# The attention tail in two parts: routing one pipeline step later, with a new order of all engines

### What does this kernel compute?

```python
def xattn(x, cond):                       # x 32x112x512, cond 32x375x512
    q = _qdq(x) @ _qdq(wq).T + bq
    k, v = split(cond @ wkv.T + bkv)
    attn = softmax(einsum('bnhd,bmhd->bhnm', q, k) / sqrt(32))
    o = einsum('bhnm,bmhd->bnhd', attn, v).reshape(B, N, C)
    return _qdq(o) @ _qdq(wp).T + bp
x = x + xattn(_layernorm(x), ctx_2048)
h = _layernorm(x)
xn = w_norm * h * rsqrt(mean(h * h) + 1e-6)
probs = softmax(xn @ w_router)            # 32 experts
w_topk, sel = top_k(probs, 4)
pos = rank of each (row, choice) among those of its expert; valid = pos < 256
out = sum over choices of w_topk * valid * expert(xn)   # silu(x @ w_gate) * (x @ w_up) @ w_down
out = x + h + out + sigmoid(xn @ w_shared_gate) * shared(xn)
```

### What was edited?

The tail is split in two. The first part (o, oqT, wp, residual, norm, xn, base) stays one step behind attend. The second, called route (transposes of xn, logits, top 4, slots, scatter), runs two steps behind, so that a step also holds route(b - 2), and one more step, of route alone, stands at the end. The lists of all four engines are reordered, the stores of the two parts are issued separately, the route turns count on a semaphore of their own, xn waits until TensorE has transposed the xn before, and steps 1 and 2 stand outside of the loop. The operations themselves are the same.

```diff
-            "tensor": ["ctx0", "ctx1", "o", "ctx2", "ctx3", "S0", "k2", "v0", "T0", "oqT", "S1", "T1", "wp", "T2",
-                       "k3", "S2", "T3", "PV0", "T4", "v1", "T5", "xnT", "S3", "T6", "logits", "v2", "T7", "PV1",
-                       "T8", "xqT", "k0", "pos", "T9", "q", "T10", "PV2", "T11", "k1", "qT", "PV3"],
-            "vector": ["o_sums", "ctx0", "ctx1", "o", "ctx2", "ctx3", "M0", "M1", "o_top", "o_scale", "o_inv", "k2",
-                       "LN", "M2", "M3", "wp", "x1", "ln_mv", "x1_stats", "x1_mv", "M4", "h", "M5", "xn", "k3",
-                       "x_norm", "x_top", "logits", "x_scale", "M6", "r_sum", "x_inv", "r_probs", "r_top", "r_id",
-                       "r_expert", "r_chosen", "r_mask", "M7", "p_pick", "p_slot", "p_valid", "p_row", "k0",
-                       "p_drop1", "q", "p_drop2", "p_drop3", "p_int", "k1", "qT", "p_next"],
-            "scalar": ["ctx0", "ctx1", "ctx2", "ctx3", "E0", "k2", "E1", "v0", "T0", "oqT", "T1", "E2", "E3", "T2",
-                       "k3", "T3", "E4", "rms", "E5", "T4", "PV0", "T5", "xnT", "T6", "v1", "logits", "v2", "T7",
-                       "E6", "E7", "PV1", "T8", "xqT", "k0", "T9", "T10", "T11", "PV2", "k1", "qT", "PV3"],
-            "gpsimd": ["o", "o_int", "x_res", "ln_mv", "x1_mv", "rms", "x_int", "base", "q", "scatter"],
+            "tensor": ["ctx0", "o", "ctx1", "S0", "ctx2", "xnT", "ctx3", "logits", "v1", "T0", "S1", "pos", "T1",
+                       "v0", "T2", "k3", "T3", "S2", "PV0", "T4", "k2", "T5", "k0", "T6", "oqT", "S3", "T7", "xqT",
+                       "wp", "T8", "v2", "T9", "PV1", "q", "T10", "k1", "T11", "PV2", "qT", "PV3"],
+            "vector": ["o_sums", "ctx0", "o", "ctx1", "M0", "ctx2", "ctx3", "M1", "logits", "LN", "r_sum", "r_probs",
+                       "r_top", "r_id", "r_expert", "ln_mv", "r_chosen", "r_mask", "o_top", "p_pick", "o_scale", "M2",
+                       "p_slot", "M3", "o_inv", "k3", "x_norm", "M4", "x_top", "p_valid", "p_row", "x_scale",
+                       "p_drop1", "x_inv", "p_drop2", "M5", "k2", "M6", "k0", "M7", "wp", "x1", "p_drop3", "x1_stats",
+                       "p_int", "x1_mv", "h", "q", "xn", "p_next", "k1", "qT"],
+            "scalar": ["ctx0", "ctx1", "ctx2", "xnT", "ctx3", "E0", "logits", "E1", "T0", "T1", "v1", "E2", "E3",
+                       "v0", "T2", "k3", "T3", "T4", "E4", "k2", "T5", "E5", "PV0", "T6", "oqT", "k0", "T7", "xqT",
+                       "E6", "T8", "E7", "v2", "T9", "PV1", "rms", "T10", "k1", "T11", "PV2", "qT", "PV3"],
+            "gpsimd": ["o", "o_int", "x_res", "ln_mv", "x_int", "x1_mv", "base", "q", "rms", "scatter"],
...
-        TAIL_TURNS = ["o", "oqT", "wp", "xnT", "logits", "pos"]
-        NTT = len(TAIL_TURNS)
+        TAIL_TURNS, ROUTE_TURNS = ["o", "oqT", "wp"], ["xnT", "logits", "pos"]
+        ROUTE = set(ROUTE_TURNS) | {"r_sum", "r_probs", "r_top", "r_id", "r_expert", "r_chosen", "r_mask", "p_pick", "p_slot", "p_valid",
+                                    "p_row", "p_drop1", "p_drop2", "p_drop3", "p_int", "p_next", "scatter"}
...
-        TAIL_BANK = [n for n in ORDER["tensor"] if n in TAIL_TURNS or n[:2] == "PV"]
+        TAIL_BANK = [n for n in ORDER["tensor"] if n not in PREP_TURNS and n[0] not in "ST"]
+        SHIFT = {"prep": 1, "attend": 0, "tail": -1, "route": -2}
+
+        def kind(name):
+            return "prep" if name in PREP else "attend" if name in ATTEND else "route" if name in ROUTE else "tail"
 
         def steps(eng, order, stage, tail_bank_free=None):
 
 
             def step(s, k, parts):
                 for name in order:
-                    if name in PREP:
-                        if "prep" in parts:
-                            stage(name, s + 1, 1 - k)
-                    elif name in ATTEND:
-                        if "attend" in parts:
-                            if tail_bank_free and name in TAIL_BANK:
-                                tail_bank_free(name, s, parts)
-                            stage(name, s, k)
-                    elif "tail" in parts:
+                    if kind(name) in parts:
                         if tail_bank_free and name in TAIL_BANK:
                             tail_bank_free(name, s, parts)
-                        stage(name, s - 1, 1 - k)
+                        shift = SHIFT[kind(name)]
+                        stage(name, s + shift, (k + shift) % 2)
             step(-1, 1, ("prep",))
             step(0, 0, ("prep", "attend"))
-            with eng.Fori(0, (B - 2) // 2) as i:
+            step(1, 1, ("prep", "attend", "tail"))
+            step(2, 0, ("prep", "attend", "tail", "route"))
+            with eng.Fori(0, (B - 4) // 2) as i:
                 for k in range(2):
-                    step(i * 2 + (1 + k), 1 - k, ("prep", "attend", "tail"))
-            step(B - 1, (B - 1) % 2, ("attend", "tail"))
-            step(B, B % 2, ("tail",))
+                    step(i * 2 + (3 + k), 1 - k, ("prep", "attend", "tail", "route"))
+            step(B - 1, (B - 1) % 2, ("attend", "tail", "route"))
+            step(B, B % 2, ("tail", "route"))
+            step(B + 1, (B + 1) % 2, ("route",))
...
         def v_ready(eng, b):
 
-            for m in range(KM):
-                bank, done, _ = turn(f"v{m}", b)
-                eng.wait_ge(prep_done[bank], done + 1)
+            vs = [t for t in TURNS if t[0] == "v"]
+            for bank in range(2):
+                of_bank = [t for t in vs if turn(t, b)[0] == bank]
+                if of_bank:
+                    eng.wait_ge(prep_done[bank], turn(of_bank[-1], b)[1] + 1)
 
         def tail_count(name, b):
-            return b * NTT + (TAIL_TURNS.index(name) + 1)
+            return b * len(TAIL_TURNS) + (TAIL_TURNS.index(name) + 1)
+
+        def route_count(name, b):
+            return b * len(ROUTE_TURNS) + (ROUTE_TURNS.index(name) + 1)
...
-                def store(b):
+                def store_rows(b):
                     rows = bass.ds(b * N, N)
                     settled(sp, base_ready, b + 1)
                     sp.dma_start(dr.base[rows, :], base[:, :]).then_inc(base_stored, 16)
                     settled(sp, xn_ready, b + 1)
                     sp.dma_start(dr.xn[rows, :], xn[:, :]).then_inc(xn_stored, 16)
+
+                def store_route(b):
+                    rows = bass.ds(b * N, N)
...
+                load(3)
+                load_residual(1)
+                store_rows(0)
+                with sp.Fori(1, B - 3) as i:
                     load(i + 3)
                     load_residual(i + 1)
-                    store(i)
+                    store_route(i - 1)
+                    store_rows(i)
                 for b in range(B - 3, B):
                     if b + 1 < B:
                         load_residual(b + 1)
-                    store(b)
+                    store_route(b - 1)
+                    store_rows(b)
+                store_route(B - 1)
...
+                        if not isinstance(b, int) or b > 0:
+                            dve.wait_ge(route_full, route_count("xnT", b - 1))
...
+                def bank_read(name, b):
+
+                    if isinstance(b, int):
+                        b = min(b, B - 1)
+                        if b < 0:
+                            return
                     if name[:2] == "PV":
-                        wait(pe, oT_ready, s * NG + (int(name[2]) + 1))
+                        pe.wait_ge(oT_ready, b * NG + (int(name[2]) + 1))
                     elif name == "o":
-                        wait(pe, o_scaled, s)
+                        pe.wait_ge(o_scaled, b + 1)
                     elif name == "oqT":
-                        wait(pe, oqT_ready, s)
+                        pe.wait_ge(oqT_ready, b + 1)
                     elif name == "wp":
-                        wait(pe, x1_step, s * 2 - 1)
+                        pe.wait_ge(x1_step, b * 2 + 1)
                     elif name == "xnT":
-                        wait(pe, xnT_ready, s)
+                        pe.wait_ge(xnT_ready, b + 1)
                     elif name == "logits":
-                        wait(pe, exps_ready, s)
+                        pe.wait_ge(exps_ready, b + 1)
                     else:
-                        wait(pe, pos_read, s)
+                        pe.wait_ge(pos_read, b + 1)
 
                 def tail_bank_free(name, s, parts):
 
-                    here = [n for n in TAIL_BANK if ("attend" if n[:2] == "PV" else "tail") in parts]
+                    here = [n for n in TAIL_BANK if kind(n) in parts]
                     at = here.index(name)
                     if at:
-                        bank_read(here[at - 1], s)
+                        bank_read(here[at - 1], s + SHIFT[kind(here[at - 1])])
                     else:
-                        tails = [n for n in TAIL_BANK if n[:2] != "PV"]
-                        bank_read(tails[-1], s - 1)
-                        bank_read(f"PV{NG - 1}", s - 1)
```

(26 more changed lines are left out.)

### What does the profiler show before the change?

How to read it: one execution, slowest core, us unless ns; L and a number is a source line. 1 busy time by engine, 2 the same in 40 slices (tenths; PEclk the granted TensorE clock), 3 DMA queues, 4 the chain that set the end, 5 groups by cost and what they waited for, 6 DMA issues and landing times. The chain is left out here.

```text
span 2388.1 us, 49230 instructions
## 1 busy us (share of the span) xinstructions
PE 2230.5 (93%) x16404; PEld 1875.9 (79%) x16404; DVE 1331.3 (56%) x2759; ACT 1139.4 (48%) x2692; POOL 1034.3 (43%) x1062
## 2 busy tenths in 40 slices
PE   4999999999999999999963999999989999999999
PEld 3787887788877878877843999999867877877877
DVE  3466666666666666666643776767553233233333
ACT  2566666666666666666632666666431011011010
POOL 0134434434334344344332222222166855856857
PEclk9999999999999999999956999999989999999999
DMA  3121211211211112112104776767732132231221
GB/s 115 38 66 32 64 56 41 64 46 50 64 38 58 64 32 64 63 33 64 37 27 147 241 243 230 253 226 249 281 115 85 56 106 71 70 101 51 95 71 53
DMA packets 154191, 230.74 MB, mean 97 GB/s; under 512 B 52432, under 2 KB 85200, under 8 KB 154160
## 3 DMA queue, kind: packets, MB, share of 16 engines
q1 hardware_dynamic: 135984, 184.13, 23.1%
q0 software_dynamic: 18176, 46.21, 6.6%
HBM read 183.93 MB, written 46.36 MB: 96 GB/s over the span
## 5 line engine op out<-in xcount | busy, mean ns | idle before, releaser
L1292 ACT ACTIVATE sact_g<-g_ps 128x512 f32<-128x512 f32 x77 | 46.2, 599 | 564.6 <-PE u_ps L1240 564.6
L742 PE MATMUL prep_ps<-ctxT,wkvT 128*128 128x376 f32 x1536 | 296.6, 342 | 18.4 <-DVE ctxT L502 17.5
L707 ACT ACTIVATE probs<-s_ps,neg_max 112x375 f32<-112x375 f32 x512 | 287.3, 577 | 51.7 <-DVE neg_max L547 51.7
L742 PE MATMUL prep_ps<-wkvT,ctxT 128*125 128x512 f32 x1152 | 287.8, 399 | 0.0
L547 DVE TENSOR_REDUCE neg_max<-s_ps 112x2 f32<-112x750 f32 x256 | 233.1, 932 | 97.1 <-PE s_ps L796 97.1
L742 PEld LDWEIGHTS prep_ps<-ctxT,wkvT 128*128 128x128 f32 x1536 | 259.6, 190 | 29.0 <-DVE ctxT L502 26.8
L714 ACT ACTIVATE pT<-pt_ps 125x448 f32<-125x448 f32 x384 | 211.1, 550 | 142.4 <-PE pt_ps L805 142.4
L1317 DVE TENSOR_TENSOR sprod<-sact_g,u_ps 128x512 f32<-128x512 f32 x77 | 53.0, 688 | 402.4 <-ACT sact_g L1292 402.4
L805 PEld LDWEIGHTS pt_ps<-ident,probs 112*125 112x125 f32 x1536 | 206.5, 192 | 79.3 <-ACT pT L714 45.5
L805 PE MATMUL pt_ps<-ident,probs 112*125 112x112 f32 x1536 | 257.7, 291 | 7.0 <-ACT probs L707 3.4
L1240 PE MATMUL g_ps<-sxT,sgate 128*128 128x512 f32 x924 | 224.3, 392 | 23.0 <-DVE sxT L1310 23.0
(11 more groups left out here) (181 smaller groups left out, 3964.1 us busy)
## 6 DMA issues: line engine op xcount, KB each, us to landing
ctx_in<-in_ctx_dram SPq DMA_DIRECT2D x32, 750.0 KB
gate_in<-in_L_ffn_w_gate_dram SPq DMA_DIRECT2D x32, 704.0 KB, 4.6
up_in<-in_L_ffn_w_up_dram SPq DMA_DIRECT2D x32, 704.0 KB, 6.1
down_in<-in_L_ffn_w_down_dram SPq DMA_DIRECT2D x32, 512.0 KB, 6.9
expert_rows<-y SPq DMA_DIRECT2D x32, 512.0 KB, 2.7
x_in<-in_x_dram SPq DMA_DIRECT2D x32, 224.0 KB, 2.5
x_res<-in_x_dram SPq DMA_DIRECT2D x32, 224.0 KB, 8.5
base_rows<-base SPq DMA_DIRECT2D x32, 224.0 KB, 3.4
```

Source lines behind the costliest of these rows:

```text
L707: act.activation(probs[:, c % 2, head % HG, 0:M], s_ps[0:N, head % HG, 0:M], ACT.Exp, bias=neg_max[:, head:head + 1], accum_out=sums[k][:, ...
L742: done = nc.tensor.matmul(out, left[i], right[j], start=first and n == 0, stop=last and n == 2)
```

### What were the times without the change?

| | us |
|---|---|
| median of 3 executions | 2390.95 (2389.56 to 2391.18) |
| the profiled execution's own time | 2389.9 |
| its span in the trace | 2388.1 |
| TensorE (PE) busy | 2230.5 (93%) |
| VectorE (DVE) busy | 1331.3 (56%) |
| ScalarE (ACT) busy | 1139.4 (48%) |
| GpSimd (POOL) busy | 1034.3 (43%) |

### What was expected?

TensorE was taken to set the pace. New waits of 1.3 us a step for 1.1 before gave plus 6 us over 30 steps, the drain 2; about plus 8, shaded to 6: 2397 us, range 2374 to 2418.

### What happened to the run time?

Faster: a run takes 1.3% less time than it did.

The changed kernel takes 2360.05 us (median of 4 executions, 2359.01 to 2360.87) against 2391.0 us, a ratio of 0.9871 with a 95% interval of 0.9856 to 0.9886. It is 31 us faster. The prediction was 2397 us with a range of 2374 to 2418.

A forecast was written before the change was run, and what follows sets the result against it.

The forecast's parts named there:

- That TensorE sets the pace: Attention part, 160 to 1100 us: TensorE is busy for 911.67 of 940 us at full clock.
- its waits of 1.1 us a step: Head of the step, context transposes and first projection: TensorE idles 1.1 us a step; closing this saves at best 33 us.
- The sum of new waits, 1.3 us a step: Whole pipeline step: 1.3 us of waits for the 1.1 before, plus 0.2 times 30, or 6 us.
- 0.35 us before the logits: TensorE before the logits: they need ScalarE's copy of the transposed rows right before them, a 0.35 us wait a step.
- 0.3 before v1: TensorE before v1: an estimated new wait of 0.3 us a step.
- 0.5 before T0 and the position matmul: TensorE before T0 and the position matmul, which follows soon after S1 while the mask is being made: 0.5 us a step.
- 0.15 at k1: Step end: base and q bias on GpSimd, then VectorE's xn, precede k1, which frees the next ctx0's bank: 0.15 us.
- the mask: VectorE, before the position matmul: reciprocal to mask's end takes 2.5 us and begins only after M1 and LN.
- The interleaving: Head of the step: o transposes, S0, normed-row transposes and logits between context transposes take away about 0.8 us a step.
- The drain: End of the pipeline: a further routing step, and the last tail waits for the routing ahead of it; about 2 us.
- The strongest way to the other side: Mask and copies come in time: 0.5 us of waits a step, 18 us saved less the drain's 2, 2375 us.

### Why was the prediction wrong?

The prediction was 6 us slower, and the kernel became 31 us faster.

**The cause of the 31 us.** The step of one batch became 1.04 us shorter, from 36.39 to 35.35 us, in 31 steps. Two things did it, and they need each other. The head of the step is interleaved with other work, of which the routing's transposes and logits are the necessary part. With the head alone put back in the old order the kernel took 2389.5 us, so that 0.86 us a step and all but 1 to 3 us of the gain hang on it. And the transposes of the probabilities stand at better places: they take 5.39 us a step instead of 5.98, and with two of them put behind a single short turn the kernel took 2370.9 us, 10.8 more than after. These two amounts are not to be added: with the head alone in the old order the transposes still took 5.39 us, and the step was only 0.18 us shorter than before, as the head had become slower by nearly as much. In that run two VectorE operations of the routing were as fast as in the kernel after (0.29 and 0.15 us, against 0.60 and 1.06 before), so a less loaded VectorE is not the cause.

**That TensorE sets the pace, and that its waits of 1.1 us a step lie at the head**, at the context transposes and the first projection, was right. All three of those waits are gone from the trace.

**The sum of new waits, 1.3 us a step, was the step that failed.** The prediction set it against the 1.1 us of before and so forecast a longer step. It held 0.35 us before the logits, 0.3 before v1, 0.5 before T0 and the position matmul and 0.15 at k1. The trace has 0.48 before the logits (12.6 us in 26 steps) and almost nothing else: 0.2 us in all before the position matmul, none listed before T0, v1 or ctx0. So the logits wait was a little low and the other three, 0.95 us together, did not come. All idle time of TensorE is 0.56 us a step where the sum had 1.3: 0.74 x 31 is 23 us. The largest part was the mask, which the position matmul needs. I took 2.5 us from the reciprocal to the mask's end, as before, and TensorE at the position matmul too early. After, it takes 2.35 us, with one operation of it on VectorE at 0.29 us instead of 0.60, and v1 with T0 and S1 just cover it. These lines of VectorE and TensorE in the kernel after show it:

```profile
643.84 0.17 DVE L625 RECIPROCAL l_rsum<-l_sum 112x1 f32<-112x1 f32 x1
...
645.47 0.29 DVE L642 TENSOR_TENSOR chosen<-expert_ids,top_f 112x128 f32<-112x128 f32 x1
645.72 0.77 PE L813 MATMUL s_ps<-kT,qT 32*112 32x376 f32 x12
645.80 0.39 DVE L647 TENSOR_REDUCE mask<-chosen 112x32 bf16<-112x128 f32 x1
...
646.43 0.22 PE L865 MATMUL tail_ps<-mask,before 112*112 112x32 bf16 x1
```

The mask is ready at 646.19, and the matmul starts at 646.43, 0.71 us after S1 began at 645.72, which is what S1 takes everywhere. A hand-made timeline that is off by 0.3 us in several places can't decide whether a wait of 0.3 us exists.

The sum was also not consistent in itself. The interleaving was to take away 0.8 of the 1.1 us, which leaves 0.3, and with the new waits of 1.3 that makes 1.6 us, not 1.3. Counted so, the forecast would have been some 9 us higher, and further off.

**A term was missing.** The prediction looked only at TensorE's recorded idle time and so took 1.1 us a step for all that could be won. 0.5 us a step more came out of its busy time, most of it from the transposes of the probabilities (0.59 us a step, with other turns a little longer). Half of them stood directly behind a score turn S or a product turn PV before, and two of 12 do after. A transpose there takes 0.10 us longer (0.46 us instead of 0.36 with a projection next). Waiting for ScalarE's copy of the bank costs less, 0.03 us in the one place where the same neighbours can be compared. How much of the 0.59 us each of the two makes is estimated from these prices, and no run changed the copies alone. So the most that could be won was not 1.1 x 31, some 33 us, but as an estimate at least 1.6 x 31, some 50. The two errors, 0.74 and 0.5 us a step, are 38 us, and the forecast was off by 37.

By the Trainium skill, "TensorE: Matmul & The Clock Gate", section "Step-by-step: what each phase is for", TensorE pulls a weight load ahead of running matmuls when the row groups do not conflict or the load goes to the background weight buffer, and so hides it. The trace agrees where a transpose stands behind a projection: in the kernel after its load starts 0.06 to 0.23 us before it. Behind S or PV the trace does not show it: there the load starts with the transpose, after 0.17 to 0.26 us of idle time of the weight loads.

**The drain** was put at 2 us and measured at 3.2. In the last tail, what the output projection needs waits for VectorE to finish the routing of the batch ahead: from the last o transposes to oqT 6.7 us pass before and 11.7 after.

**The strongest way to the other side**, 0.5 us of waits left and 2375 us, had the waits right (0.56 us of idle time a step) and still missed 15 us, by the missing term (0.5 x 31).

**What the later routing is for.** With the later routing alone and the old order, the kernel took 2402.5 us, 10 slower than before, 6.4 of it in the drain. With the interleaved head and the routing left where it was, it took 2425.8 us, 33 slower, for a wait of 1.3 us ahead of the first projection. Only together do they gain. With the end of the step alone in the new order (k1 earlier), it took 2390.2 us, no change: 0.36 us a step was saved in front of the head, and the head gave back more than half of it.

**What the old head costs.** Of the 0.86 us a step, 0.33 is the logits' longer wait for ScalarE's copy, as the last context transposes no longer stand between. The other 0.53 is in turns that became longer: the context transposes by 0.26 us, the o transposes by 0.22 and the xn transposes by 0.21, less 0.18 at the logits.

### What carries over to other kernels?

When a stretch passes through two banks and two other engines in turn, TensorE needs other ready turns between its own there, and turns of an older batch are ready; shifting a stage by a step is worth nothing by itself, only for the order that it makes possible. Look at the time from the start of one turn to the start of the next as well as at idle time: an engine that is 97% busy here held another 0.5 us a step inside that busy time. Where a profile names who ended a wait, compare the same turn in a second trace before believing it. A saving in front of a paced stretch does not count until the stretch itself is faster.

### What did the runs show of the hardware?

Two VectorE operations took longer while GpSimd worked at the same time. The two groups of after:

```profile
L642 DVE TENSOR_TENSOR chosen<-expert_ids,top_f 112x128 f32<-112x128 f32 x26 | 7.6, 293 | 0.0
...
L681 DVE CAST row_i<-row 112x4 int32<-112x4 f32 x27 | 4.1, 153 | 0.0
```

In the kernel before, the same comparison took 601 ns and the same cast of four columns 1062 ns, in every one of 26 steps. There the comparison ran beside one GpSimd operation (644.54 to 645.15 us), and the cast (652.04 to 653.10) ended with GpSimd's q bias (651.79 to 653.08); after, GpSimd is idle at both places. Not every operation is slower: the reduction to the mask took 0.40 us beside GpSimd before and 0.39 without it after. The Trainium skill, "SBUF — State Buffer", section "🔬 SBUF: two separate sides", says that the two engines share a port pair, and that GpSimd or a VectorE operation with two inputs in SBUF or in a two-port mode, whichever starts first, holds it for its whole instruction. The trace agrees: the cast ended 0.02 us after GpSimd did. VectorE's whole busy time fell from 1331.3 to 1288.8 us for the same 2759 instructions.

TensorE's clock fell in one kernel with a longer wait: with the interleaved head and early routing, where TensorE waits 1.3 us in every step, the granted clock went to 0.50 (1.2 GHz) for 3.4 us ten times, one fall every 112.6 us, and stood at 2.4 GHz between. The kernels with waits of up to 0.8 us there show no such fall in the middle of this part. Why the clock falls after every third of these waits and not after each is not shown.
